# Expert tiles of a graph layer: one row space for both tables, 39 tiles for 48, and results scattered to their tokens

## What was changed

Both tables share one set of regions, one for each expert. The first takes only 17 tiles, all of them full, that blocks 0 to 5 are sure to hold; the rows that are left go into the second, of 22 tiles, with the rows of blocks 6 and 7. No tile runs between the steps of block 7: 17 run beside its chain and 22 after. A slot row now has 130 words: the normalised row, the row to which its result goes, and its probability. A tile's result is scaled by that probability on VectorE (ScalarE copied it before), and GpSimd scatters it in two indirect transfers to that row, one area for a token's first expert and one for its second. Plain loads and two additions per block replace the gathers; those of blocks 0 to 5 run once 31 tiles are stored. On TensorE the turning back of tile i−2 moves between the two halves of the first matmul of tile i, into a PSUM bank of its own, and the low part of the weights is made by VectorE for all tiles (by GpSimd for 24 before).

```diff
-GROUP_BLOCKS = (6, 2)
-CAP = tuple(n * NB for n in GROUP_BLOCKS)
-TILES = tuple((TOP * c // TS + E - 1 + 1) // 2 * 2 for c in CAP)
+CLOSED = 6
+ROW = D + 2
+FULL_TILES = TOP * CLOSED * NB // TS - (E - 1)
+SETTLED_TILES = TOP * CLOSED * NB // TS + (E - 1)
+ALL_TILES = TOP * N // TS + (E - 1)
+GROUP_TILES = (FULL_TILES, ALL_TILES - FULL_TILES)
 def plan(b):
     if b == BLOCKS:
-        return [(None, [], LAST_CHAIN.get(t, []), IN_BODY_7 + t) for t in range(TILES[0] - IN_BODY_7)]
+        return [(None, [], LAST_CHAIN.get(t, []), t) for t in range(FULL_TILES)]
...
# sync
+            def load_sums(b):
+                for i in range(TOP):
+                    r = i * N + b * NB
+                    sp.dma_start(yin[:, b, i, :], result_rows[r:r + NB, :].rearrange("(p j) d -> p (j d)", j=JT))\
+                        .then_inc(y_in[b], 16)
...
+            for b in range(CLOSED):
+                store_out(b)
+            stored_by(sp, ALL_TILES)
+            for b in range(CLOSED, BLOCKS):
+                load_sums(b)
+            for b in range(CLOSED, BLOCKS):
+                store_out(b)
# gpsimd
+            def give_back(i):
+                pool.wait_ge(t_out, i + 1)
+                for a in range(TA):
+                    pool.indirect_dma_start(
+                        out=result_rows[:, :], in_=tyr[:, i % YR, a * D:a * D + D], in_offset=None,
+                        out_offset=bass.IndirectOffsetOnAxis(
+                            ap=xr[:, i % XR, a, AT_ROW:AT_ROW + 1].bitcast(U32), axis=0)).then_inc(t_stored[i % YR], 16)
...
+            for _, _, stages, i in plan(BLOCKS):
+                if i >= 2:
+                    give_back(i - 2)
+                if "normT" in stages:
+                    make_rows(BLOCKS - 1)
+                if "rank" in stages:
+                    scatter(BLOCKS - 1)
+            for i in range(FULL_TILES, ALL_TILES + 2):
+                give_back(i - 2)
-            for g in range(2):
-                gather(g)
# tensor
+            def tiles(i):
+                if i + 1 < ALL_TILES:
+                    turn_tile(i + 1)
+                if 0 <= i < ALL_TILES:
+                    up_pair(i, 0)
+                if i >= 2:
+                    return_tile(i - 2)
+                if 0 <= i < ALL_TILES:
+                    up_pair(i, 1)
+                if 1 <= i <= ALL_TILES:
+                    down_tile(i - 1)
# scalar
-            def return_tile(i, slot):
-                par = slot % 2
-                wait(act, t_stored[par], 8 * (i - par))
-                act.wait_ge(t_rows, i + 1)
-                nc.scalar.activation(tyr[:, par, :], ty[:, TS:2 * TS], ACT.Copy).then_inc(t_out, 1)
# vector
+            def returned_tile(i):
+                if i >= YR:
+                    dve.wait_ge(t_stored[i % YR], 16 * TA * used(i - YR, YR))
+                dve.wait_ge(t_rows, i + 1)
+                for a in range(TA):
+                    last = nc.vector.tensor_scalar(tyr[:, i % YR, a * D:a * D + D], back[:, a * D:a * D + D],
+                                                   xr[:, i % XR, a, AT_PROB:AT_PROB + 1], None, ALU.mult)
+                last.then_inc(t_out, 1)
+            def sum_up(b):
+                if b == 0:
+                    dve.wait_ge(kept_in, 16 * BLOCKS)
+                dve.wait_ge(y_in[b], 16 * TOP)
+                nc.vector.tensor_tensor(kept[:, b, :], kept[:, b, :], yin[:, b, 0, :], ALU.add).then_inc(sum_step, 1)
+                dve.wait_ge(sum_step, b + 1)
+                nc.vector.tensor_tensor(kept[:, b, :], kept[:, b, :], yin[:, b, 1, :], ALU.add).then_inc(summed, 1)
+            def tiles(i):
+                if i + 1 < ALL_TILES:
+                    turned_tile(i + 1)
+                if i >= 2:
+                    returned_tile(i - 2)
+                if i + 1 < ALL_TILES:
+                    weights_low(i + 1)
+                if SETTLED_TILES + 4 <= i < SETTLED_TILES + 4 + CLOSED:
+                    sum_up(i - SETTLED_TILES - 4)
```

More of the change, by code:

```diff
@@ L52 @@
 TA = TS // P
-GROUP_BLOCKS = (6, 2)
-CAP = tuple(n * NB for n in GROUP_BLOCKS)
-STRIDE = tuple(c + TS for c in CAP)
-TILES = tuple((TOP * c // TS + E - 1 + 1) // 2 * 2 for c in CAP)
-FIRST_TILE = (0, TILES[0])
-ALL_TILES = sum(TILES)
+MT = N // TS
+CLOSED = 6
+REGION = N + TS
+EMPTY_ROW = E * REGION
+SPARE = E - 1
+ROW = D + 2
+AT_ROW, AT_PROB = D, D + 1
+FULL_TILES = TOP * CLOSED * NB // TS - (E - 1)
+SETTLED_TILES = TOP * CLOSED * NB // TS + (E - 1)
+ALL_TILES = TOP * N // TS + (E - 1)
+GROUP_TILES = (FULL_TILES, ALL_TILES - FULL_TILES)
+FIRST_TILE = (0, FULL_TILES)
+STRIDE = (4680, 1)
+TILES = (TOP * MT + E + SPARE, 1)
+SEG = 2 * E
 WR = 4
+XR = 6
+YR = 4
 WS = 2 * HID
@@ L95, in plan @@
         split = [t + AHEAD] if t + AHEAD < KT or b < BLOCKS - 1 else []
-        stages = [x for x in CHAIN.get(t, []) if b > 0 and (x != "close" or b == GROUP_BLOCKS[0])]
-        before, after = ((t + u - FIRST_STEP) * IN_BODY_7 // (KT - FIRST_STEP) for u in range(2))
-        turns.append((t, split, stages, before if b == BLOCKS - 1 and before >= 0 and after > before else None))
+        stages = [x for x in CHAIN.get(t, []) if b > 0 and (x != "close" or b == CLOSED)]
+        turns.append((t, split, stages, -1 if b == BLOCKS - 1 and t == TURN_AHEAD else None))
     return turns
@@ L124, in gnn_mixture @@
         ll = sb("ll", [P, 2, NB], F32R)
-        lnr = sb("lnr", [P, NB])
-        KEEP = NB + 2 * TOP * JT
-        keep = sb("keep", [P, KEEP])
+        rowsrc = [sb(f"rowsrc{i}", [P, JT, ROW]) for i in range(TOP)]
+        keep = sb("keep", [P, NB])
         xres = sb("xres", [P, NB])
@@ L163, in gnn_mixture @@
         chosen = sb("chosen", [P, (JT + 1) * E])
-        bases = [sb(f"base{g}", [P, E]) for g in range(2)]
+        bases = sb("bases", [P, E])
         nextslot = sb("nextslot", [P, E])
@@ L196, in gnn_mixture @@
         upP = [ctx.enter_context(nc.psum_tensor(f"up{i}", [P, NB], F32)) for i in range(2)]
+        back = acc[0]
         tin = ctx.enter_context(nc.psum_tensor("tin", [P, NB], F32))
@@ L234, in gnn_mixture @@
         scatters, scattered, table_step, tables = sem("scatters"), sem("scattered"), sem("table_step"), sem("tables")
-        rows_in = [sem(f"rows_in{i}") for i in range(WR)]
+        rows_in = [sem(f"rows_in{i}") for i in range(XR)]
         weights_in = [sem(f"weights_in{i}") for i in range(WR)]
@@ L240, in gnn_mixture @@
         root_ready = sem("root_ready")
[L242 to L245, removed]
+        t_whi, t_wlo = sem("t_whi"), sem("t_wlo")
+        t_stored = [sem(f"t_stored{i}") for i in range(YR)]
+        rows_made, kept_in = sem("rows_made"), sem("kept_in")
+        y_in = [sem(f"y_in{b}") for b in range(BLOCKS)]
         sum_step, summed = sem("sum_step"), sem("summed")
-        locate_step, located = sem("locate_step"), sem("located")
         out_dma = sem("out_dma")
+        CONSTS = 9
         LN_STEPS, TOP_STEPS, RANK_STEPS = 8, 5, 3
@@ L263, in bodies, with used, stored_by @@
             body(1, 1, plan(1))
-            with eng.Fori(1, GROUP_BLOCKS[0] // 2) as k:
+            with eng.Fori(1, CLOSED // 2) as k:
                 for par in range(2):
                     body(2 * k + par, par, plan(2))
-            for b in range(GROUP_BLOCKS[0], BLOCKS + 1):
+            for b in range(CLOSED, BLOCKS + 1):
                 body(b, b % 2, plan(b))
[L270 to L304, removed]
-        def group(i):
[L308 to L319, removed]
+        def used(i, ring):
+            return i // ring + 1
+        def stored_by(eng, tiles):
+            for k in range(YR):
+                eng.wait_ge(t_stored[k], 16 * TA * ((tiles - k + YR - 1) // YR))
+        def group(i):
+            return 0 if i < FIRST_TILE[1] else 1
         block = ctx.enter_context(nc.Block())
@@ L364, in group_ready, with empty_behind @@
+            def empty_behind():
+                sp.wait_ge(ends_known, 1)
+                sp.wait_ge(empty_made, 2)
+                for e in range(E):
+                    at = sp.value_load(ends_at[0:1, e:e + 1], min_val=0, max_val=E * REGION - TS)
+                    sp.dma_start(tile_rows(slot_rows[bass.ds(at, TS), :]), empty[:, e, :, :]).then_inc(empty_out, 16)
             def group_ready(g):
                 sp.wait_ge(tables, g + 1)
-                sp.wait_ge(scattered, 16 * TOP * JT * (GROUP_BLOCKS[0] if g == 0 else BLOCKS))
@@ new lines, in group_ready, with store_out @@
+                if g == 1:
+                    sp.wait_ge(empty_out, 16 * (SPARE + E))
+            def load_sums(b):
[3 more added lines that the diff above has]
+                        .then_inc(y_in[b], 16)
+            def store_out(b):
+                sp.wait_ge(summed, b + 1)
+                sp.dma_start(out[b], kept[:, b, :]).then_inc(out_dma, 16)
@@ new lines, in tiles @@
+            def tiles(i):
+                if i + 2 < ALL_TILES:
+                    if i + 2 == FIRST_TILE[1]:
+                        group_ready(1)
```

(170 more changed lines are left out.)

357 lines of the change are left out of this document (153 added, 204 removed).

## The computation

```python
def reference(x, adj, ...):                       # x [4096, 128], adj [4096, 4096]
    def conv(x, a, eps, W, b):                    # two of these, on layernorm(x) and on x2, same adj
        ax = a @ x
        h = ax + (1.0 + eps[0]) * ax
        for i in range(3):
            h = relu(h @ W[i].T + b[i])
        return h
    x = x + concat(conv1, conv2) @ Wm.T + bm
    t = layernorm(x)
    gate_scores = t @ Wg.T + bg                   # 8 experts
    topk_scores, topk_idx = top_k(gate_scores, 2)
    topk_probs = softmax(topk_scores)
    combine = sum(topk_probs[..., None] * one_hot(topk_idx, 8), axis=-2)
    out = 0
    for e in range(8):                            # hidden 512
        h = relu(t @ W1[e].T + b1[e])
        y = h @ W2[e].T + b2[e]
        out = out + combine[..., e:e+1] * y
    return x + out
```

## Baseline

| | |
|---|---|
| device time, median of 3 (lowest to highest) | 706.14 us (705.9 to 706.73) |
| the profiled execution: its time, its span | 709.2 us, 706.3 us |
| mean granted TensorE clock, as a share of full speed | 0.980 |
| PE busy | 622.2 us (88%) |
| PEld (weight load) busy | 509.7 us (72%) |
| ACT (ScalarE) busy | 418.1 us (59%) |
| DVE (VectorE) busy | 384.7 us (54%) |
| POOL (GpSimd) busy | 198.2 us (28%) |
| chain that ended last, by engine | PE 69%; DVE 12%; issue 7%; ACT 5%; POOL 3%; DMA 2% |

### Profiler output for the unedited kernel

The page is one execution under the profiler, slowest core; times in us unless marked ns, Lnnn a source line. Parts: engine busy times, 40 slices in busy tenths (PEclk is TensorE's granted clock), DMA queues, the critical chain, the costliest instruction groups (busy, mean ns, idle before and its releaser), DMA issues.

```text
span 706.3 us, 10830 instructions
## 1 busy us (share of the span) xinstructions
PE 622.2 (88%) x3112; PEld 509.7 (72%) x3112; DVE 384.7 (54%) x1087; ACT 418.1 (59%) x835; POOL 198.2 (28%) x210
## 2 busy tenths in 40 slices
PE   4676899999999899999999998999989988899830
PEld 3444687887887787887887787888877877777720
DVE  6888757557557466666656764533122552322462
ACT  3333665565566465575475476766687776777610
POOL 2233200400400400220300352214433253177755
PEclk9999999999999999999999999999999999999975
DMA  7554444744654635555554378553556468677542
GB/s 268 179 179 150 164 149 151 234 153 149 228 160 150 195 135 178 181 177 169 190 177 155 134 249 295 185 199 129 165 181 219 154 221 265 191 230 237 185 146 71
DMA packets 50913, 129.37 MB, mean 183 GB/s; under 512 B 7728, under 2 KB 20016, under 8 KB 50864
## 3 DMA queue, kind: packets, MB, share of 16 engines
q1 hardware_dynamic: 45360, 116.16, 49.7%
q0 software_dynamic: 5504, 12.66, 5.5%
HBM read 111.94 MB, written 16.84 MB: 182 GB/s over the span
## 4 chain that ended last, share of the span: by engine, by line
PE 69%; DVE 12%; issue 7%; ACT 5%; POOL 3%; DMA 2%; POOLq 1%; SPq 0%; DVEq 0%; ACTq 0%
PE ty L640 12%; PE up L546 8%; PE up L547 8%; PE up L548 8%; PE acc L546 7%; PE acc L548 7%; PE acc L547 7%; DVE Al L809 4%; PE lay L546 2%; PE lay L548 2%; PE ty L647 2%; PE lay L547 2%; POOL gathered L496 2%; ACT tyT L767 2%; DVE stats L820 2%
## 5 line engine op out<-in xcount | busy, mean ns | idle before, releaser
L809 DVE TENSOR_TENSOR Al<-raw,Ah 128x512 fp32r<-128x512 f32 x256 | 182.2, 731 | 92.9 <-ACT Ah L677 91.4
L677 ACT ACTIVATE Ah<-raw 128x512 fp32r<-128x512 f32 x256 | 156.6, 630 | 79.9 <-PE up L548 40.1
L471 POOL DMA_INDIRECT slots<-lnr,slots x64 | 65.4, 1021 | 300.6 <-DVE slots L939 236.4
L546 PE MATMUL up<-Ah,Xh 128*128 128x512 f32 x256 | 105.5, 412 | 28.9 <-DVE Al L809 17.7
L546 PE MATMUL acc<-Ah,Xh 128*128 128x512 f32 x256 | 103.1, 403 | 0.0
L547 PE MATMUL up<-Al,Xh 128*128 128x512 f32 x256 | 101.3, 396 | 0.0
L548 PE MATMUL up<-Ah,Xl 128*128 128x512 f32 x256 | 101.3, 396 | 0.0
L548 PE MATMUL acc<-Ah,Xl 128*128 128x512 f32 x256 | 100.0, 391 | 0.0
L547 PE MATMUL acc<-Al,Xh 128*128 128x512 f32 x256 | 99.8, 390 | 0.0
L640 PE MATMUL ty<-th,wbuf 128*128 128x256 f32 x384 | 91.6, 381 | 7.7 <-ACT tyr L762 7.5
L546 PEld LDWEIGHTS up<-Ah,Xh 128*128 128x128 f32 x256 | 49.0, 192 | 49.3 <-DVE Al L809 23.2
(11 more groups left out here) (144 smaller groups left out, 942.8 us busy)
## 6 DMA issues: line engine op xcount, KB each, us to landing
raw<-adj_l SPq DMA_DIRECT2D x128, 512.0 KB, 3.4
wbuf<-wraw SPq DMA_DIRECT2D x48, 516.0 KB, 4.0
xr<-slots SPq DMA_DIRECT2D x48, 128.0 KB, 2.5
results<-tyr SPq DMA_DIRECT2D x48, 128.0 KB
keepd<-keep SPq DMA_DIRECT2D x8, 264.0 KB, 4.3
kept<-keepd POOLq DMA_DIRECT2D x8, 264.0 KB, 3.5
th<-x_rows SPq DMA_DIRECT2D x8, 256.0 KB, 2.7
rawx<-x_rows SPq DMA_DIRECT2D x8, 256.0 KB, 3.1
```

What stands on the lines that cost most here:

```text
L471: pool.indirect_dma_start(out=xs[g][:, :], in_=lnr[:, at:at + D], in_offset=None, out_offset=bass.IndirectOffsetOnAxis(ap=slots[:, p:p + 1 ...
L546: pe.matmul(ps, wh, ih, start=start, stop=False)
L677: return nc.scalar.activation(dst, src, ACT.Copy)
L809: return nc.vector.tensor_tensor(dst, src, f(hi), ALU.subtract)
```

## Expected

Where the change acts, the kernel was taken as bound first by TensorE, then by GpSimd. The terms summed as 706.1 − 36.5 + 12.6 − 6 − 18.5 = 657.7 us, forecast as 658 us, range 645 to 675.

## Measured

The edit saved 5.8% of the run time.

The kernel after takes 665.08 us as a median of four runs (662.41 to 667.18), the one before 706.02 us (703.97 to 706.73); the ratio is 0.942, with a 95% interval from 0.938 to 0.946. That is 40.9 us less. The profiled execution is the quickest of the four: 662.41 us, with a span of 660.2 us.

What follows compares the result with a forecast made beforehand.

Steps and rivals of the forecast that it cites:

- Tiles out of the last block: In the last adjacency block: the twelve tiles between its matmuls go out, so it ends about 36.5 us sooner.
- three more behind it: Behind the last block: 39 tiles instead of 36, at 4.21 us each, add 12.6 us.
- A shorter turn: TensorE's turn per tile: new order and one copy fewer on ScalarE save 0.15 us each, −6 us over 39.
- Waiting for the second table: At the second table, together with waiting for the last scatters: can cost a few us more, outside the sum.
- The end: Behind the last tile's copy: scatters, plain loads and additions replace gathers, some 13 us instead of 31.6, so −18.5 us.
- The strongest way to slower: Every tile's scatters hold up VectorE's scaling; 1.4 us per TensorE turn, 55 us over 39, gives 712 us; slower 0.04.

## Afterwards

### Why the prediction was right, and which terms were off

**Verdict.** Forecast were 658 us (645 to 675) and faster with a chance of 0.95; measured were 665.08 us. The main cause of the gain is the number of tiles: with nine more tiles behind the last one, 48 as before, the new kernel took 698.09 us, 33.0 us more of the 40.9 us gained. The rest is a sum of gains and losses. Replacing the indirect gathers alone by plain loads, in the old kernel, brought 9.0 us. Putting back the old order on TensorE alone, in the new kernel, cost 8.7 us. Against them stand two losses of the new kernel: TensorE idles 15.7 us between the two tables, and an adjacency block takes 54.67 us for 53.58. With eight row slots in place of six the new kernel took 652.14 us, and parts of both losses came back. Each was measured by itself, in one kernel or the other, and they need not add up. Making the low part of the weights on VectorE for all tiles was not tried by itself.

**Tiles out of the last block, three more behind it.** The block was to end 36.5 us sooner, from a 55.1 us period of the blocks without tiles in them. It ended 33.8 us sooner, at 468.73 instead of 502.54. Part of the difference is the slower adjacency: with eight row slots, and blocks of 53.63 us, it ended at 463.42, 39.1 us sooner. Not twelve tiles were done in the old block but ten (80 of the 384 second matmuls) and the first half of an eleventh, so the new kernel has one and a half more behind it, not three. By these ends a tile in the block had cost 3.2 to 3.7 us (an estimate: 33.8 or 39.1 over 10.5), and behind it the new kernel pays 3.60 us. So moving tiles out of the block gained little by itself, if anything; having nine fewer did. No run moved them alone.

**A shorter turn.** The estimate was 0.15 us off the 4.21 us of a tile, with no measurement behind it, from matmuls put between the bias step and the turning back and one copy less on ScalarE. It was mis-sized: the tile takes 3.60 us, 0.61 us less. Before, the turning back of tile i−2 stood ahead of the first matmul of tile i and waited for ScalarE's bias step in 29 turns (12.5 us); between the halves it finds that step done, but for the last two tiles. With the old order alone put back, a tile took 4.22 us again, although the copy was still off ScalarE and the turning back still had its own PSUM bank. Those two gave nothing to the length of that turn; what does not occur any more is the wait for the copy of an earlier tile's results, 7.5 us in nine turns before.

**Waiting for the second table.** The forecast put this at a few us more; this term failed most, with the turn. TensorE idled 15.7 us in all between 525 and 552 us, 9.6 of them just before the second table. The rows of the last block need eight scatters, 10.3 us of GpSimd, which go out ahead of the results of tile 10; the row slot that tile 16 needs is free only when those results have landed, and SyncE, which issues in order, holds the stores of the empty rows and the second table's loads behind that one load. Two more slots took that wait away and 12.9 us off the kernel, but TensorE then still idled 10.9 us: the load of tile 16's weights waited for its own slot, and the eight empty stores, their landing and the first row load still came one after the other, from 529.5 to 543.06. Between the profiled executions the stretch up to the second table gave 3.8 us and the faster adjacency 5.3. So the wait for a row slot was the smaller part of the stall; that the place of the empty stores in the queue is the larger one is read from the chain of waits and was not tried. In the trace the scatters' instructions last 0.96 us each, and tile 10's result landed 2.23 us after its second scatter was issued, so behind the end of that instruction. The Trainium skill, in "Perfetto Trace Analysis", section "DMA Instruction — SWDGE (GPSIMD)", says that the profiled end of a transfer issued by GpSimd is the end of its descriptors' making and not of the data's movement; the landing behind the instruction agrees with that.

**The end.** A tail of 13 us was forecast for 31.6. The new tail is 13.5 us, from the scaling of the last tile at 646.71: its scatters start at 647.59 and 649.05, behind those of the tile before, the second lands 2.23 us after its start, the loads take 3.07 us, and four additions of 0.70 us each, and a store follow. The old tail was mis-sized: the copy at 674.68 us, from which it was counted, is that of the tile before the last, and behind the last tile's copy (678.34) it was 28.0 us. The term gained 14.5 us, not 18.5. With plain loads in the old kernel the tail fell to 14.7 us, so the gathers' one-after-the-other issue was indeed what filled it. The net gain there was only 9.0 us, because the last tile's copy came 4.1 us later.

**Why the terms still met the total.** The stretch from the last adjacency matmul to the last tile's results was forecast to grow by 12.6 − 6 = 6.6 us and grew by 2.2 (178.0 for 175.8). That the errors in it nearly cancel is luck: the turn was underrated by 39 × 0.46 = 18 us and the tiles behind the block overcounted by 1.5 × 4.21 = 6 us, and against both stand the stall of 15.7 us, put at a few, and waits behind it. The sum came to 657.7 us, and the span of the profiled execution is 660.2: the block ends 2.7 us later than summed, the stretch between is 4.4 us shorter, and the end gains 4.0 us less. Its time is another 2.2 us over its span, and it was the quickest of four runs, 2.7 us under their median; that makes up the 7.4 us.

**The strongest way to slower.** It was that the scatters would hold up VectorE's scaling, as one instruction of that kind had taken 1425 ns in the old kernel. It did not happen: 78 scalings took 329 to 354 ns beside 78 scatters. The Trainium skill, in "SBUF — State Buffer", section "SBUF: two separate sides", says that VectorE and GpSimd exclude each other on a shared pair of ports only for certain VectorE instructions, those in a two-port mode or, against a GpSimd instruction that reads SBUF, those with two inputs in SBUF; this scaling reads its rows from PSUM, and the trace shows no stall on it.

### What to carry to other kernels

When a grouped matmul rounds every group up to whole tiles once per table, carrying the rest of one table into the next saves whole tiles, and a tile's price can be read from the distance of neighbouring tiles before anything is built. At the seam between two stages, follow the queue that issues in order: one load that waits for a free slot holds up everything behind it, needed or not, and when that wait is taken away the next one in the queue can take its place. When an experiment meets the expected time, look in its trace where the time went: here more than half of the gain between the two profiled executions lay in a stage that the edit was not aimed at. A small reordering on the bounding engine that puts independent work in front of a dependent step can be worth more than taking instructions off the engine that it waits for.

### What the runs showed of the hardware

The granted clock of TensorE fell during the 9.6 us of idling at the seam: it was 1.00 from 542 to 546 us, 0.50 from 549 to 556, in the last 3 us of the idling and the first 4 of the work behind it, and 1.00 again from 558. The same matmul of 256 columns, modelled at 0.28 us before and after, stands at 0.41 us at 553.11. The Trainium skill, in "TensorE: Matmul & The Clock Gate", section "What's actually happening", names two levels, 1.2 and 2.4 GHz; 0.50 and 1.00 agree with them.

The same matmuls of the adjacency took 2% longer in one kernel than in another at the same granted clock of 1.00: a block, some 246 matmuls, took 54.67 us in the kernel after, 53.58 in the kernel before and 53.63 with eight row slots in place of six. The cause is open.

A small load took longer beside many big ones. In the kernel after, the loads of the first six blocks' sums (256 KB each) and the second table's rows (130 KB) share a queue near the end, and the DMA engines are fully busy; the last row load on the chain took 4.88 us there, against 2.12 us at the seam:

```profile
630.22 4.88 DMA xr<-slots
...
630.00:640.00 10.00, 8.57 (x58) 7.69 (x59) 5.95 (x12) 6.04 (x15) 3.75 (x4) 1.00 1.01 376
```

With eight slots the same load took 6.58 us. How much of the time this costs was not tried by itself.
